# Two graph layers on one core: the last row group of the adjacency is turned by transposing DMAs instead of on TensorE

## What was changed

The 64 transposes of the last row group (S = 3) on TensorE, their copies out of PSUM and the row-sum passes of that group go. ScalarE writes `at_hi`'s part of each 128 x 1024 piece untransposed as float16 (`last_high`, with the row sum), VectorE the rest (`last_low`), and 16 DMAs issued by SyncE turn the pieces into `at_hi` and `at_lo` (256 KB each). The first two pair loads move behind them, as their tile holds the float16 pieces. The column sums of the group are now passes over the turned matrix: blocks 0 to 4 on ScalarE (two passes each), 5 to 15 on VectorE (one each). The last layer-norm blocks 12 to 15 are handled one to a pair in the loop over pairs, and GpSimd's power for the degrees comes after the store of block 11.

```diff
+    OWN = 5
...
+        sa_h = sa[:, :, :, :].rearrange("p n k f -> p (n k f)").bitcast(F16).rearrange("p (s c) -> p s c", s=J)
+        nat_l = nat[:, :, :].rearrange("p j n -> p (j n)").bitcast(F16).rearrange("p (j h t c) -> p j h t c", j=J, h=2, t=2)
...
-                sp.wait_ge(tb_ready, NS * NB)
-                sp.wait_ge(rs_done, NS * 2 * J)
+                for h in range(2):
+                    sp.wait_ge(tr_lo[k // J * 2 + h], 16)
...
-                    sp.wait_ge(s1_ready, NB)
+                    for s in range(J + 2 * n, J + 2 * n + 2):
+                        sp.wait_ge(tr_hi[s], 16)
+                    sp.wait_ge(nl_done, J + 2 * n + 2)
...
+            def transpose_last(*ns):
+
+                for n in ns:
+                    j, h = n // 2, n % 2
+                    k, c = slice(h * H, (h + 1) * H), slice((NZD + j) * P, (NZD + j + 1) * P)
+                    sp.wait_ge(nh_done, n + 1)
+                    sp.dma_start_transpose(at_hi[:, k, c], sa_h[:, n % J, :]).then_inc(tr_hi[n], 16)
+                    sp.wait_ge(nl_done, n + 1)
+                    sp.dma_start_transpose(at_lo[:, k, c], nat_l[:, j, h, 0, :]).then_inc(tr_lo[n], 16)
...
-            load_pair(0)
-            load_pair(1)
             load_x(5)
             load_x(6)
             load_half(3, 0)
             load_x(7)
             load_half(3, 1)
             load_x(8)
-            for m in range(9, NZD + 1):
-                load_x(m)
+            transpose_last(0, 1, 2, 3)
+            load_x(9)
+            transpose_last(4, 5)
+            load_x(10)
+            transpose_last(6)
+            load_x(11)
+            load_pair(0)
+            transpose_last(7)
+            load_x(12)
+            load_pair(1)
             for k in range(H - 2):
...
+            def last_high(*ns):
+
+                for n in ns:
+                    j, h = n // 2, n % 2
+                    act.wait_ge(sc_done, NS)
+                    act.wait_ge(ld_nat[j][h], 16 * NS)
+                    if n >= J:
+                        act.wait_ge(tr_hi[n - J], 16)
+                        act.wait_ge(nl_done, n - J + 1)
+                    nc.scalar.activation(sa_h[:, n % J, :], nat[:, j, h * (N // 2):(h + 1) * (N // 2)], ACT.Copy,
+                                         scale=s_a[:, NS - 1:NS], accum_out=rowsum[:, NZD + j, h:h + 1]).then_inc(nh_done, 1)
+
+            def act_columns(*ks):
+
+                for k in ks:
+                    if k == 0:
+                        for n in range(0, 2 * J, 2):
+                            act.wait_ge(tr_hi[n], 16)
+                            act.wait_ge(tr_lo[n], 16)
+                    act.wait_ge(rs_done, 2 * NZD)
+                    for t, (a, s) in enumerate(((at_hi, colsum), (at_lo, lowsum))):
+                        if 2 * k + t > 0:
+                            act.wait_ge(ls_done, 2 * k + t)
+                        nc.scalar.activation(dump[:, 0:F], a[:, k, (NS - 1) * F:], ACT.Copy,
+                                             accum_out=s[:, k, NS - 1:NS]).then_inc(ls_done, 1)
...
-            for j in range(J):
-                sum_rows(3, j, 0)
-            sum_rows(3, 0, 1)
-            sum_rows(3, 1, 1)
             x1_out(6)
-            sum_rows(3, 2, 1)
-            sum_rows(3, 3, 1)
-            at_high(3, 0, 1, 2, 3, 4, 5, 6)
+            last_high(0, 1, 2, 3, 4, 5, 6, 7)
             x1_out(7)
-            at_high(3, 7, 8, 9, 10)
             x1_out(8)
-            at_high(3, 11, 12, 13, 14)
             x1_out(9)
-            at_high(3, 15)
             x1_out(10)
-
+            act_columns(0, 1)
             x1_out(11)
+            act_columns(*range(2, OWN))
             b_high(0)
             b_high(1)
-            x1_out(12)
-            x1_out(13)
-            x1_out(14)
             for n in range(2, NP):
+                if n < 2 + J:
+                    x1_out(NZD + n - 2)
                 b_high(n)
...
+            def last_low(*ns):
+
+                for n in ns:
+                    j, h = n // 2, n % 2
+                    dve.wait_ge(nh_done, n + 1)
+                    nc.vector.scalar_tensor_tensor(out=nat_l[:, j, h, 0, :], in0=nat[:, j, h * (N // 2):(h + 1) * (N // 2)],
+                                                   scalar=s_a[:, NS - 1:NS], in1=sa_h[:, n % J, :], op0=ALU.mult,
+                                                   op1=ALU.subtract).then_inc(nl_done, 1)
+
+            def last_columns(*ks):
+
+                for k in ks:
+                    if k in (OWN, H):
+                        for n in range(k // H, 2 * J, 2):
+                            dve.wait_ge(tr_hi[n], 16)
+                            dve.wait_ge(tr_lo[n], 16)
+                    if k > OWN:
+                        dve.wait_ge(cs_done, k - OWN)
+                    nc.vector.tensor_tensor_reduce(bb[:, 1, 0, 0, :], at_hi[:, k, (NS - 1) * F:], at_lo[:, k, (NS - 1) * F:],
+                                                   1.0, 0.0, ALU.add, ALU.add, colsum[:, k, NS - 1:NS]).then_inc(cs_done, 1)
...
-            at_low(3, 0, 1)
+            last_low(0, 1, 2, 3)
             moments(7)
-            at_low(3, 2)
+            last_low(4)
             nc.vector.tensor_reduce(bsc[:, 0:1], pow2[:, :], AX.X, ALU.max).then_inc(dg_step, 1)
-            at_low(3, 3)
+            last_low(5)
             dve.wait_ge(dg_step, 1)
             nc.vector.tensor_scalar(bsc[:, 0:1], bsc[:, 0:1], 4.0, 2.0, ALU.mult, ALU.add).then_inc(dg_step, 1)
-            at_low(3, 4)
+            moments(8)
+            last_low(6)
             dve.wait_ge(dg_step, 2)
             nc.vector.tensor_scalar(bsc[:, 3:4].bitcast(I32), bsc[:, 0:1].bitcast(I32), EXPONENT, None,
                                     ALU.bitwise_and).then_inc(dg_step, 1)
-            at_low(3, 5)
-            moments(8)
+            last_low(7)
             dve.wait_ge(dg_step, 3)
             nc.vector.tensor_scalar(bsc[:, 1:2], bsc[:, 3:4], 1.0 / TOP, None, ALU.mult).then_inc(dg_step, 1)
-            at_low(3, 6, 7, 8)
+            dve.wait_ge(nh_done, 2 * J)
             dve.wait_ge(dg_step, 4)
             nc.vector.reciprocal(bsc[:, 2:3], bsc[:, 1:2]).then_inc(dg_step, 1)
             moments(9)
-            at_low(3, 9, 10, 11)
-            dve.wait_ge(rs_done, 2 * NB)
+            nc.vector.tensor_scalar(rowsum[:, NZD:NB, :], rowsum[:, NZD:NB, :], inv_a[:, NS - 1:NS], None,
+                                    ALU.mult).then_inc(rs_scaled, 1)
+            moments(10)
+            dve.wait_ge(rs_done, 2 * NZD)
+            dve.wait_ge(rs_scaled, 1)
             nc.vector.scalar_tensor_tensor(out=deg[:, :], in0=rowsum[:, :, 0], scalar=1.0, in1=rowsum[:, :, 1],
                                            op0=ALU.mult, op1=ALU.add).then_inc(dg_step, 1)
-            for S in range(NS - 1):
-                at_low(3, 12 + S)
+            moments(11)
+            last_columns(*range(OWN, H))
+            add(0)
+            last_columns(*range(H, NB))
+            dve.wait_ge(ls_done, 2 * OWN)
+            dve.wait_ge(cs_done, NB - OWN)
+            nc.vector.tensor_tensor(colsum[:, :, :], colsum[:, :, :], lowsum[:, :, :], ALU.add).then_inc(cs_sum, 1)
+            dve.wait_ge(cs_sum, 1)
+            for S in range(NS):
                 degree_term(S)
-            at_low(3, 15)
-            degree_term(NS - 1)
-            moments(10)
 
             dve.wait_ge(dg_step, 10)
             step(dg_step, 11, nc.vector.tensor_scalar(deg[:, :], deg[:, :], 0.5, 1.0, ALU.mult, ALU.add))
             nc.vector.tensor_scalar(degm[:, :], deg[:, :], 1e-30, None, ALU.max).then_inc(dg_step, 1)
-            moments(11)
-            add(0)
             add(1)
             dve.wait_ge(dg_pow, 1)
             step(dg_step, 13, nc.vector.scalar_tensor_tensor(out=dinv[:, :], in0=deg[:, :], scalar=0.0,
@@ -854,17 +928,11 @@
             nc.vector.tensor_scalar(eu[:, :], dinv[:, :], bsc[:, 1:2], 0.5 * US / ZS, ALU.mult, ALU.mult).then_inc(eu_done, 1)
             b_low(0)
             b_low(1)
-            moments(12)
-            add(2)
-            moments(13)
-            add(3)
-            moments(14)
             for n in range(2, NP):
                 G, p = n // H, n % H
-                if n == 3:
-                    moments(15)
-                if n >= 4:
-                    add(n)
+                if n < 2 + J:
+                    moments(NZD + n - 2)
+                add(n)
                 if G > 0 and 2 <= p < 2 + J:
                     u_low(J * (G - 1) + p - 2)
                 b_low(n)
...
+                            if S == NS - 2:
+                                spread(S + 1)
+                            elif at == 2:
                                 turn(S + 1, 2)
                                 spread(S + 1)
                             else:
                                 turn(S + 1, at)
-                        if j == 0:
+                        if S == NS - 1 and k == 0:
```

(52 more changed lines are left out.)

## The computation

```python
def q(v, alpha, n):                        # 4-bit levels: n = 15
    return round(min(v / alpha, 1.0) * n) / n * alpha

# x: 2048 x 512, adj: 2048 x 2048 (sparse values, stored dense), float32
# layer 0
support = relu((q(x) / act_delta) @ (weight_q / wgt_delta) * act_delta * wgt_delta)
y0 = (adj / sf) @ (q(support) / support_delta) * sf * support_delta
x1 = layernorm(x + y0)
# layer 1
a   = (adj + adj.T) * 0.5 + I
deg = sum(a, axis=1)
d   = where(deg > 0, deg ** -0.5, 0)
y1  = adj @ (d[:, None] * a * d[None, :])   # written (Coefficient2 @ adj') @ x,
y1  = y1 @ x1                               # with Coefficient2 = A = adj
out = layernorm(x1 + y1)
```

## Baseline

| | before |
|---|---|
| time, median of 3 | 529.79 us |
| the profiled execution, its own time | 530.59 us |
| its span | 528.5 us |
| PE busy | 519.6 us (98%), 2618 matmuls and transposes |
| VectorE (DVE) busy | 313.5 us (59%) |
| ScalarE (ACT) busy | 195.1 us (37%) |
| GpSimd (POOL) busy | 96.9 us (18%) |
| granted TensorE clock, 40 slices | 9 tenths or more in each |
| DMA | 63.34 MB, 120 GB/s over the span |
| DMA share, 100 to 150 / 150 to 200 us | 0.63 / 0.51 |
| TensorE's longest wait for another engine after 125 us, outside the last 10 us | 0.5 us |

### One profiled run, no edit

The page is one execution under the profiler, slowest core; times in us unless marked ns, Lnnn a source line. Parts: engine busy times, 40 slices in busy tenths (PEclk is TensorE's granted clock), DMA queues, the critical chain, the costliest instruction groups (busy, mean ns, idle before and its releaser), DMA issues.

```text
span 528.5 us, 6722 instructions
## 1 busy us (share of the span) xinstructions
PE 519.6 (98%) x2618; PEld 273.0 (52%) x2618; DVE 313.5 (59%) x469; ACT 195.1 (37%) x361; POOL 96.9 (18%) x185
## 2 busy tenths in 40 slices
PE   8999999999999999999999999999999999999996
PEld 7688656455564444444444444444444444444444
DVE  5897788987798555889879979831031211111122
ACT  3688767888773233233233233311011010010000
POOL 2554000544256463000000000000011100010001
PEclk9999999999999999999999999999999999999999
DMA  8900545958436633323323233303022111112111
GB/s 291 404 22 1 182 176 164 307 189 292 184 120 232 211 134 120 103 100 117 116 84 120 87 113 98 102 0 120 0 81 79 41 64 57 40 41 79 41 40 40
DMA packets 27240, 63.34 MB, mean 120 GB/s; under 512 B 2633, under 2 KB 2889, under 8 KB 27081
## 3 DMA queue, kind: packets, MB, share of 16 engines
q1 hardware_dynamic: 24816, 55.45, 30.9%
q0 software_dynamic: 2240, 7.34, 3.6%
q10 hardware_dynamic: 152, 0.13, 0.1%
HBM read 50.33 MB, written 11.53 MB: 117 GB/s over the span
## 4 chain that ended last, share of the span: by engine, by line
PE 60%; DVE 0%; POOLq 0%; DVEq 0%; issue 0%; POOL 0%
PE ps L1084 31%; PE ps L1061 28%; DVE bb L729 0%; POOLq L49 0%; DVE x1t L891 0%; DVE lnb L881 0%; DVEq L49 0%; DVE bst L884 0%; DVE mv L886 0%; POOL rv L387 0%
## 5 line engine op out<-in xcount | busy, mean ns | idle before, releaser
L1061 PE MATMUL ps<-nat,bb 128*128 128x512 f16 x768 | 166.1, 379 | 0.1
L1061 PEld LDWEIGHTS ps<-nat,bb 128*128 128x128 f16 x768 | 75.0, 98 | 91.0 <-DVE bb L729 0.6
L697 DVE SCALAR_TENSOR_TENSOR lnb<-ps,c,lnb 128x512 f32<-128x512 f32 x31 | 23.2, 747 | 130.5 <-PE ps L1084 130.3
L991 PE MATMUL ps<-q_u,at_hi 128*128 128x512 f16 x256 | 97.0, 379 | 0.0
L991 PE MATMUL ps<-q_u,at_lo 128*128 128x512 f16 x256 | 97.0, 379 | 0.0
L440 ACT ACTIVATE x1t<-lnb,rv 128x512 f32<-128x512 f32 x31 | 25.2, 811 | 173.3 <-POOL rv L360 173.3
L472 ACT ACTIVATE bb<-sa,dk 128x512 f16<-128x512 f32 x64 | 43.9, 716 | 101.9 <-DVE sa L713 57.0
L1084 PE MATMUL ps<-nat,at_hi 128*128 128x512 f16 (+2 forms) x272 | 76.7, 366 | 0.0
L1084 PE MATMUL ps<-q_u,at_hi 128*128 128x512 f16 (+2 forms) x272 | 76.7, 366 | 0.0
L729 DVE SCALAR_TENSOR_TENSOR bb<-sa,dk,bb 128x512 f16<-128x512 f32 x64 | 47.1, 763 | 31.5 <-ACT bb L472 31.2
L353 POOL TENSOR_TENSOR rv<-mv,cst 128x1 f32<-128x1 f32 x15 | 2.9, 190 | 291.1 <-DVE mv L702 291.1
(11 more groups left out here) (105 smaller groups left out, 480.7 us busy)
## 6 DMA issues: line engine op xcount, KB each, us to landing
nat<-in_adj_dram SPq DMA_DIRECT2D x32, 512.0 KB, 7.6
sa<-in_adj_dram SPq DMA_DIRECT2D x32, 512.0 KB, 3.6
lnb<-in_x_dram SPq DMA_DIRECT2D x16, 256.0 KB, 3.2
x_scratch<-x1t POOLq DMA_DIRECT2D x16, 256.0 KB, 2.8
lnb<-x_scratch SPq DMA_DIRECT2D x16, 256.0 KB, 2.7
out_dram<-x1t SPq DMA_DIRECT2D x15, 256.0 KB, 2.0
at_hi<-in_x_dram SPq DMA_DIRECT2D x3, 1024.0 KB, 12.8
z_scratch<-bb POOLq DMA_DIRECT2D x12, 256.0 KB, 3.7
```

What stands on the lines that cost most here:

```text
L697: nc.vector.scalar_tensor_tensor(out=ts[:, i, :], in0=src, scalar=scale, in1=xe[:, i, :], op0=ALU.mult, op1=ALU.add).then_inc(freed, 1)
L991: mm = nc.tensor.matmul(ps[:, m % J, :], a[:, k, m * P:(m + 1) * P], q_sb[:, k, :], start=(k == 0 and a is at_hi), stop=(k == NB - 1 and a ...
L1061: mm = nc.tensor.matmul(ps[:, u_bank(i), :], bb[:, n % 2, a, kk, j * P:(j + 1) * P], z[:, k, t, :], start=(k == 0 and a + t == 0), stop=(k ...
```

## Expected

TensorE was taken to bound the kernel, with a floor of 522.7 us. The kernel before, 529.8, less 7.1 for the transposes plus about 1 lost in the pairs gave 523.8 us, range 522.3 to 534.

## On the chip

The edit cost 2.5% of the run time.

The changed kernel takes 543.86 us (median of 4 runs, 541.57 to 544.49) against 529.97 us (529.70 to 530.63) for the kernel before on the same chip: 13.9 us slower, ratio 1.0252 with a 95% interval of 1.0221 to 1.0284.

A forecast was written before the change was run, and what follows sets the result against it.

The forecast's parts named there:

- What TensorE saves: On TensorE, a turn of four transposes between two matmuls costs 0.45 us; the last row group's sixteen cost 7.1 us.
- The last row group's product would not stall on the DMAs: Group 3 on TensorE, from about 157 us, four transposing DMAs per block 6.9 us apart: no wait ends last there.
- The first pair, estimated for about 179 us: Before the second product: first pair ready at about 179 us, ahead of TensorE's need at about 184.4.
- The 13 us behind it: From last DMA to first pair: sums 5.5, degrees 2, second pair's addition 3, root's last steps 1, first halves 1.5 us.
- break-even of 2.3 us a DMA: Pace of the sixteen transposing DMAs at which the change neither gains nor loses; 1.5 us each was assumed.
- the root's last steps: Between the degrees and the first pair's first halves: the end of the root, put at 1 us.
- The lead should absorb: VectorE's layer-norm blocks (1.6 us) beside pairs (4.1) exceed TensorE's 5.2 for four pairs; up to 1 us lost.
- The rival that I named: Transposing DMAs hold the queue 3 us each, stalling group 3 and the degrees: about 541 us; slower had chance 0.27.

## Afterwards

### Why the prediction was wrong

I had predicted 523.8 us with a range of 522.3 to 534; the kernel took 543.86.

**The main cause.** The kernel is 13.9 us slower because the work that feeds TensorE's second product came late and then came too slowly, while the 64 transposes taken away (sixteen turns of four) save 7.1 us. The largest part is an order in ScalarE's queue: the layer-norm output of blocks 12 to 15, which waits for GpSimd, stands ahead of the first halves of pairs 2 to 5, so that a pair takes 8.95 us where TensorE needs 5.2. With only these two calls swapped the kernel took 534.71 us, 9.2 us less. The other part is the first pair, whose second halves start at 192.65 us instead of 179.19; TensorE stands still for 7.85 us and then runs at 1.2 GHz for a while. This part is larger than the saving: with the two calls swapped the kernel is still slower than the one before (534.71 us against 530.06).

**What TensorE saves: right.** I took 0.45 us a turn of four transposes, 7.1 us for sixteen. TensorE's other work is unchanged, and with these 7.1 us the gaps and the slow clock add up to within half a microsecond of the difference between the two profiled spans.

**The last row group's product would not stall on the DMAs: right.** It runs without a wait from about 157.8 us, where it begins, to 185.6. The margin was thin: its last block begins at about 178.5 us and needs the last transposing DMA, which landed at 176.5.

**The first pair, estimated for about 179 us: wrong by 13 us, and this is the step that failed first.** I added up VectorE's work behind the last transposing DMA, 13 us, and let that DMA land at 166 us, at 1.5 us each. It was issued from 169.15 to 172.7 us and landed at 176.5: sixteen took 30.2 us to issue, 1.9 us each, with three x loads and a pair load between them, and the last took 7.3 us from issue to landing. So the landing, a term of my sum, came 10.5 us late. The 13 us behind it were nearly right: 13.9 from the first of the eight sums that need the last DMA, at 178.75 us, to the second halves. By my own break-even of 2.3 us a DMA, 1.9 would still have left the kernel faster, so the pace by itself is not the miss. VectorE's queue was not waiting for that DMA alone. It stood 8.7 us waiting for x of blocks 10 and 11, which were issued behind transposing DMAs. Behind that, hidden, lay the layer-norm round through VectorE, GpSimd and ScalarE, 5.24 us a block, which started with block 7 at 156.7 instead of 148.3 us since ScalarE's pieces wait for their tile. Taking one away alone gave nothing: on top of the two swapped calls (534.71 us), with the x loads issued by ScalarE the kernel took 535.68 us, with ScalarE's output of block 7 ahead of the last two pieces 535.73; with both, 533.38. How the first gap divides among the DMAs' landing, the loads behind them and the round stays open. Leaving the column sums of the last group out gave 4.3 us, as GpSimd's power and the store of block 11 were next in line. I had also put the root's last steps at 1 us; GpSimd's power alone is 3.9 us here, though VectorE adds a pair meanwhile.

**"The lead should absorb" the layer-norm blocks, with up to 1 us lost: wrong, 7.3 us of gaps.** I compared VectorE's sum of 1.6 + 4.1 us with TensorE's 5.2. But no engine's busy time sets this pace: of the 8.95 us VectorE is idle for 3.0 and ScalarE for 6.2, waiting for one another and for GpSimd, whose root took 3.2 us. The round has to be followed in the order of each queue. And there was no lead any more to absorb anything. Both placings show it: with the blocks put back where the kernel before had them the time was 543.33 us, as much as with one per pair. Pair 2 then followed the first pairs by 19.8 us, and by 19.9 in the kernel before, where this cost nothing because TensorE began at 191.5 us and reached pair 2 only at about 201.9. Of the orders tried only pairs first on ScalarE helped.

**The slow clock: left out.** Granted clock 1.00 in the last row group's product, 0.50 of 2.4 GHz after TensorE stood still for 7.85 us, and 0.76 in the stretch from 230 to 235 us, after the second of the two gaps of 3.6 us; after the first it stayed at 1.00. By the length of the matmul stretches it costs 3.8 us, over a quarter of the difference. The Trainium skill, "TensorE: Matmul & The Clock Gate", section "What's actually happening", has just these two levels, chosen by how busy TensorE was of late; the trace agrees, with 0.50 in the stretch from 190 to 195 us. A late pair is therefore dearer than its wait.

**The rival that I named was near in time by luck, and wrong in most of its mechanism.** I gave 541 us to transposing DMAs of 3 us each that stall the last row group's product and delay the degrees. They take 1.9 us each and stall no product; the degrees did come late, but because the last DMA landed at 176.5 us and other waits held the queues, not because of a last landing at 191. With plain copies in their place (the data then lie untransposed) the kernel still took 540.39 us, so that transposing itself is worth some 3.5 us by the medians, with intervals that overlap. The rest of the late first pair goes with sixteen DMAs in this order: they held tiles and queue places that other work needed.

### What to carry to other kernels

When work is moved off the bottleneck engine, don't only add up the new path to its deadline: list everything that shared a queue or a tile with the new instructions, and follow each such wait one step further, to what would stop that instruction next. Where several engines hand a block round, the pace is the length of the round in queue order and not the largest busy time; work that TensorE waits for goes ahead of work that waits for a third engine. An arrangement that was free with a lead of 10 us must be costed anew when the lead goes.

### What the runs showed of the hardware that was not expected

- A transposing DMA of 256 KB keeps the issuing queue for 1.3 us when nothing disturbs it, a plain copy of the same tile 0.6 to 0.7 us; from issue to landing the transposing ones took no longer (medians 3.3 and 4.5 us against 4.7 and 4.9). The Trainium skill, "Advanced Engine Details and Errata", section "X-Bar Transpose (TRN2)", calls transposing DMAs as fast as regular ones. For the landing this case agrees; for the pace of a row of them it does not, 30.2 us for sixteen against 23.0.
- Sixteen of them beside the other traffic are issued in 30.2 us, 16 x 256 KB at 139 GB/s, and the DMA engines are busy all the while (in the profile's count a share of 1.09 from 155 to 173 us, against 0.62 before). Issuing the x loads from another engine brought no time by itself (535.68 us against 534.71). The Trainium skill, "DMA: Bandwidth & Descriptors", section "Rules for kernel authors", says that spreading DMAs over issuing engines doesn't add bandwidth, since all share the same 16, and saves issue time only. The run agrees as far as it goes: x was there in time, which is the issue time saved, but another wait stood behind it.
- GpSimd's power over 128 x 16 took 3.90 us in the changed kernel, all of it beside VectorE's sum of the second pair but the last 1.0 us; 2.92 us in the kernel before, where a pair sum ran beside it too; and 2.94 us without column sums of the last row group, where VectorE stood idle. The layer-norm root on GpSimd took 3.2 us beside a pair sum (blocks 11 and 13 to 15) and 1.2 us for blocks 8 to 10. What decides this was not tried.
